# A mixture-of-experts up-projection on two row halves of the array, and idle products at other places

**Profile.** How to read it: one execution, slowest core, us unless ns; L and a number is a source line. 1 busy time by engine, 2 the same in 40 slices (tenths; PEclk the granted TensorE clock), 3 DMA queues, 4 the chain that set the end, 5 groups by cost and what they waited for, 6 DMA issues and landing times.

```text
span 158.8 us, 6745 instructions
## 1 busy us (share of the span) xinstructions
PE 142.8 (90%) x2854; PEld 125.6 (79%) x2854; DVE 121.5 (77%) x337; ACT 100.4 (63%) x294; POOL 20.3 (13%) x43
## 2 busy tenths in 40 slices
PE   6979978989924899999999999999699999999884
PEld 2648736656513799999999999999599999898783
DVE  0136999996985999999999999999896725654532
ACT  2426175584634999999999999999596121403411
POOL 7976303320000000000000000000001110101000
PEclk9999999999995579999999999999955558999999
DMA  5992000000000000000000000000000000000000
GB/s 153 339 289 50 0 2 4 0 6 0 4 0 0 4 4 4 4 4 0 0 4 0 0 0 0 0 6 4 4 2 0 4 0 0 8 12 0 8 8 4
DMA packets 2320, 3.70 MB, mean 23 GB/s; under 512 B 902, under 2 KB 1277, under 8 KB 2302
## 3 DMA queue, kind: packets, MB, share of 16 engines
q1 hardware_dynamic: 1808, 2.63, 5.9%
q10 hardware_dynamic: 494, 0.80, 1.6%
HBM read 3.30 MB, written 0.14 MB: 22 GB/s over the span
## 4 chain that ended last, share of the span: by engine, by line
DVE 47%; PE 31%; issue 9%; DMA 5%; ACT 4%; ACTq 1%; DVEq 0%; POOL 0%; POOLq 0%
DVE bd L261 11%; DVE qbd L261 10%; PE ps L1116 8%; PE ps L1142 6%; PE ps L1171 6%; DVE x L717 5%; DVE q L727 5%; DMA p<-p_dram 5%; DVE score L631 2%; PE ps L945 2%; DVE hidm L842 2%; PE ps L897 1%; PE ps L877 1%; PE ps L1157 1%; ACT kT L389 1%
## 5 line engine op out<-in xcount | busy, mean ns | idle before, releaser
L410 ACT ACTIVATE bd<-x,cst 119x272 f16<-119x272 f16 (+1 forms) x63 | 30.7, 531 | 0.7 <-DVE x L711 0.2
L261 DVE TENSOR_TENSOR bd<-x,blocks 119x1360 f16<-119x1360 f16 (+1 forms) x35 | 29.4, 839 | 0.0
L1044 PE MATMUL ps<-q,qbd 119*128 119x34 f16 (+1 forms) x960 | 29.1, 178 | 0.0
L1044 PE MATMUL ps<-x,bd 119*128 119x34 f16 (+1 forms) x960 | 28.0, 180 | 0.5 <-DVE bd L261 0.5
L1044 PEld LDWEIGHTS ps<-x,bd 119*128 119x128 f16 (+1 forms) x960 | 27.4, 97 | 1.0 <-DVE bd L261 0.9
L1044 PEld LDWEIGHTS ps<-q,qbd 119*128 119x128 f16 (+1 forms) x960 | 27.5, 96 | 0.0
L410 ACT ACTIVATE qbd<-q,cst 119x272 f16<-119x272 f16 (+1 forms) x54 | 26.4, 534 | 0.3
L261 DVE TENSOR_TENSOR qbd<-q,blocks 119x1360 f16<-119x1360 f16 (+1 forms) x30 | 25.2, 839 | 0.0
L543 ACT ACTIVATE hid<-ps 128x476 f32<-128x476 f32 (+1 forms) x10 | 5.3, 534 | 21.2 <-PE ps L1142 21.2
L351 POOL TENSOR_TENSOR rstd<-powarg,exponent 119x1 f32<-119x1 f32 (+1 forms) x5 | 2.8, 551 | 107.6 <-DVE powarg L810 107.6
L1029 PE MATMUL ps<-units,times 119*128 119x170 f16 (+1 forms) x60 | 14.3, 239 | 1.6 <-DVE x L711 1.5
(11 more groups left out here) (134 smaller groups left out, 239.9 us busy)
## 6 DMA issues: line engine op xcount, KB each, us to landing
x_sb<-x_l_dram SPq DMA_DIRECT2D x4, 357.0 KB, 6.4
p<-p_dram SPq DMA_DIRECT2D x2, 256.0 KB, 8.6
p<-p_dram ACTq DMA_DIRECT2D x1, 320.0 KB, 7.3
cst<-cst_dram ACTq DMA_DIRECT2D x1, 303.5 KB, 4.3
x_sb<-x_l_dram SPq DMA_DIRECT2D x1, 204.0 KB, 8.5
p<-p_dram SPq DMA_DIRECT2D x1, 192.0 KB, 2.6
p<-p_dram ACTq DMA_DIRECT2D x1, 130.5 KB, 6.1
out_dram<-res SPq DMA_DIRECT2D x4, 29.8 KB
```

The costliest lines, as they stand in the source:

```text
L261: return engine_tt(dst[r, t, :, :, 0:n * ROWS].rearrange("p s h (g c) -> p (s h) g c", c=ROWS), src[r, t].rearrange("p s h c -> p (s h) c" ...
L410: last = nc.scalar.activation(dst[r, t, :, :, ROWS * g:ROWS * g + ROWS].rearrange("p s h c -> p (s h) c"), src[r, t].rearrange("p s h c -> ...
L1044: last = mm(out, spread_parts[r, t, i, k, :], parts[r, t, :, k, :], start=False, stop=(k == HEADS - 1 and i + j == 2))
```

**Timings so far.**

- time, median of 3 runs: 161.14 us (160.84 to 161.23)
- the profiled execution: 160.61 us, its span 158.8 us
- PE busy in the span: 142.8 us (90%)
- PEld, DVE, ACT, POOL busy: 125.6, 121.5, 100.4, 20.3 us
- mean granted TensorE clock: 0.914

**Computes.**

```python
h = patches @ W.T + b                                   # 32 images x 16 tokens, 64 features
xn = layernorm(layernorm(h)) * ln_g + ln_b              # and padding of 112 zero rows for each image
attn2_inv = pinv(attn2)                                 # six iterations of four products each
out = attn1 @ attn2_inv @ (attn3 @ v) + conv33(v)
h = h + layernorm(h) + out @ w_out + b_out
z = layernorm(h)                                        # no gain, no bias: a row's 64 features sum to 0
mask = one_hot(top_k(z @ Wg + bg, 2)).sum(-2)           # (tokens, 8)
hid = gelu(einsum('td,edh->teh', z, W1) + b1)           # 8 experts, 64 -> 128, the up-projection
y = einsum('teh,ehd->ted', hid, W2) + b2                # the down-projection
return h + einsum('ted,te->td', y, mask)
```

**Patch.** The normalised row sums to zero, so its last feature is the negative sum of the other 63. The weights of the gates and of the up-projection therefore become rows 0 to 62 minus the last row (one subtraction on GpSimd, wz minus wlast), and the bias takes the 64th row, against a feature that is always 1. A row of the array half is thus 64 long; the normalised row is written twice side by side, so that one transpose puts it on partitions 0 to 63 and on 64 to 127, and experts 0 to 3 are contracted on the lower row half, experts 4 to 7 on the upper one, in turn, into two PSUM banks. The up-projection of a tile is now one run of eight products ahead of turn_picks, and it waits for both gelus of the tile before; gelu itself is unchanged. The loads of the weights change accordingly. Idle products (stream) now stand in the last tile of gram (9 and 5), between the steps of the peak (4 and 7), and behind the third mix_of (6, with no wait); those of keep_streaming are gone.

```diff
@@ -111,8 +111,6 @@
         woutbd = v128("woutbd").rearrange("p (c n) -> p c n", c=2)
         w2 = v128("w2").rearrange("p (e d) -> p e d", e=EXPERTS)
         wqk = v65("wqk", 128).rearrange("p (c m) -> p c m", c=4)
-        wg = v65("wg", 128)
-        w1 = v65("w1", 128).rearrange("p (e h) -> p e h", e=EXPERTS)
         toep = v119("toep").rearrange("p (h c) -> p h c", h=HEADS)
         ident = const("ident")
 
@@ -165,7 +163,10 @@
         mixbd = sb("mixbd", [RMAX, TILES, HEADS, RMAX])
         farl = sb("farl", [128, RMAX], BF16)
         farr = sb("farr", [128, 4, RMAX], BF16)
-        zn = sb("zn", [RMAX, TILES, D])
+        zn = sb("zn", [RMAX, TILES, 2, D])
+        PAIR = EXPERTS + EXPERTS // 2 * HIDDEN
+        wz = sb("wz", [2 * D, PAIR])
+        wlast = sb("wlast", [2 * D, PAIR])
         zT = sb("zT", [128, TILES, RMAX])
         gate = sb("gate", [RMAX, EXPERTS])
         ahead = sb("ahead", [RMAX, 2, EXPERTS, EXPERTS])
@@ -201,6 +202,7 @@
         tokw_loaded, wv_loaded, p65_loaded = sem("tokw_loaded"), sem("wv_loaded"), sem("p65_loaded")
         p119_loaded, cst_loaded, ffn_loaded = sem("p119_loaded"), sem("cst_loaded"), sem("ffn_loaded")
         bias_loaded, tokb_loaded = sem("bias_loaded"), sem("tokb_loaded")
+        wz_loaded, wz_ready = sem("wz_loaded"), sem("wz_ready")
         stored = sem("stored")
 
         wvo_done, emb_done, xt_done, k_done, q_done, v_done = (sem(n) for n in (
@@ -271,12 +273,12 @@
         block = ctx.enter_context(nc.Block())
 
 
-        fills = [("exponent", exponent[:], -0.5), ("xnT", xnT[:], 0.0), ("p65", p65[D:, :], 0.0),
+        fills = [("exponent", exponent[:], -0.5), ("xnT", xnT[:], 0.0), ("p65", p65[D:, 0:col65["wg"][0]], 0.0),
                  ("wvo", wvo[D:, :], 0.0), ("units", units[:, :, 0, :], 0.0), ("units", units[:, :, HEADS + 1, :], 0.0), ("kT", kT[:], 0.0),
                  ("peaks", peaks[:], 0.0), ("ones2", ones2[:], S ** -0.5), ("zero", zero[:], 0.0),
                  ("bd", bd[:, 0:TILES - 1, :, :, RMAX:], 0.0), ("bd", bd[:, TILES - 1, :, :, R[-1]:], 0.0),
                  ("b2", b2[:], 0.0), ("pickT", pickT[:], 0.0), ("pickTb", pickTb[:], 0.0),
-                 ("zT", zT[D:, :, :], 0.0), ("zT", zT[D:D + 1, :, :], 1.0),
+                 ("zn", zn[:, :, :, D - 1:D], 1.0), ("wz", wz[D:, 0:EXPERTS], 0.0), ("wlast", wlast[:], 0.0),
                  ("qbd", qbd[:, 0:TILES - 1, :, :, RMAX:], 0.0), ("qbd", qbd[:, TILES - 1, :, :, R[-1]:], 0.0)]
 
         def filled(name):
@@ -290,11 +292,17 @@
                 sp.dma_start(x_sb[:, cols], x_in[:, cols]).then_inc(x_in_sem[t], 16)
             sp.dma_start(p119[:, D:], p119_in[:, D:]).then_inc(p119_loaded, 16)
 
-            sp.dma_start(p65[0:D, col65["w1"][0]:], p65_in[0:D, col65["w1"][0]:]).then_inc(ffn_loaded, 16)
             sp.dma_start(p128[:, col128["w2"][0]:], p128_in[:, col128["w2"][0]:]).then_inc(ffn_loaded, 16)
-            sp.wait_ge(pool_setup, filled("p65"))
-            bias_row = slice(col65["wg"][0], n65)
-            sp.dma_start(p65[D:D + 1, bias_row], p65_in[D:D + 1, bias_row]).then_inc(bias_loaded, 16)
+
+            first = slice(col65["wg"][0], col65["w1"][0] + EXPERTS // 2 * HIDDEN)
+            second = slice(col65["w1"][0] + EXPERTS // 2 * HIDDEN, n65)
+            for rows, cols, at in ((0, first, 0), (D, second, EXPERTS)):
+                sp.dma_start(wz[rows:rows + D - 1, at:], p65_in[0:D - 1, cols]).then_inc(wz_loaded, 16)
+                sp.dma_start(wz[rows + D - 1:rows + D, at:], p65_in[D:D + 1, cols]).then_inc(wz_loaded, 16)
+            sp.wait_ge(pool_setup, filled("wlast"))
+            for rows, cols, at in ((0, first, 0), (D, second, EXPERTS)):
+                sp.dma_start(wlast[rows:rows + D - 1, at:], p65_in[D - 1:D, cols].broadcast_to(
+                    [D - 1, cols.stop - cols.start])).then_inc(wz_loaded, 16)
             sp.wait_ge(pool_setup, filled("b2"))
             sp.dma_start(b2[0:EXPERTS, :], b2_in).then_inc(bias_loaded, 16)
             for t in range(TILES):
@@ -316,7 +324,7 @@
                                         ALU.pow).then_inc(rstd_ready, 1)
 
 
-            group_ends = [filled("pickTb"), filled("zT"), len(fills)]
+            group_ends = [filled("pickTb"), filled("wlast"), len(fills)]
             for n in range(group_ends[0]):
                 fill(n)
 
@@ -344,6 +352,10 @@
                     rstd_of(s + 1)
                 if s >= 1:
                     base_of(s - 1)
+
+            pool.wait_ge(pool_setup, filled("wz"))
+            pool.wait_ge(wz_loaded, 6 * 16)
+            nc.gpsimd.tensor_tensor(wz[:, :], wz[:, :], wlast[:, :], ALU.subtract).then_inc(wz_ready, 1)
 
             for t in range(TILES):
                 r = slice(0, R[t])
@@ -555,7 +567,7 @@
 
             def z_out(t):
                 act.wait_ge(zt_done, t + 1)
-                nc.scalar.copy(zT[0:D, t, 0:R[t]], bank(B_MISC, D, R[t])).then_inc(zT_ready, 1)
+                nc.scalar.copy(zT[:, t, 0:R[t]], bank(B_MISC, 2 * D, R[t])).then_inc(zT_ready, 1)
 
             nc.scalar.activation(warm[:, :], exponent[:, :], ACT.Gelu)
             spread_mix(3)
@@ -811,8 +823,10 @@
 
             def normalise_h2(t):
                 r = slice(0, R[t])
+                if t == 0:
+                    dve.wait_ge(pool_setup, filled("zn"))
                 dve.wait_ge(rstd2_ready, t + 1)
-                ts(zn[r, t, :], h2[r, t, :], moments[r, t, 0:1], rstd[r, t, 0:1], ALU.subtract, ALU.mult
+                ts(zn[r, t, :, 0:D - 1], h2[r, t, None, 0:D - 1].broadcast_to([R[t], 2, D - 1]), moments[r, t, 0:1], rstd[r, t, 0:1], ALU.subtract, ALU.mult
                    ).then_inc(zn_ready, 1)
 
             def choose(t):
@@ -959,6 +973,8 @@
                     pe.wait_ge(gram_read, t)
                 pe.wait_ge(xnT_ready, min(t + 3, TILES))
                 pe.wait_ge(qk_ready, 5 * min(t + 2, TILES))
+                if t == TILES - 1:
+                    stream(5, B_K)
                 pe.wait_ge(abd_ready, t + 1)
                 pe.wait_ge(abd_act_ready, t + 1)
                 for k in range(HEADS):
@@ -978,6 +994,12 @@
                         last = mm(ps[:, B_AT + t % 2, at:at + ROWS], bd[r, t, part, k, :], unit16[r, :],
                                   start=True, stop=True)
                 last.then_inc(at_done, 1)
+
+            def stream(n, b):
+
+                for _ in range(n):
+                    mm(bank(b, 128, 3 * 128), times[:, 0, :], times[:, :, :].rearrange("p n c -> p (n c)"),
+                       start=True, stop=True)
 
             def keep_clock_up(n):
 
@@ -999,6 +1021,9 @@
                 if 1 <= s <= TILES:
                     scores(s - 1)
 
+                if s == TILES + 1:
+                    pe.wait_ge(setup_done, 8)
+                    stream(9, B_K)
                 if s >= 2:
                     gram(s - 2)
                     turn_a(s - 2)
@@ -1008,13 +1033,13 @@
             pe.wait_ge(peak_ready, 1)
             nc.tensor.transpose(bank(B_PEAK, 2, RMAX), peak[:, :], ident[0:RMAX, 0:RMAX]
                                 ).then_inc(peakT_done, 1)
+            stream(4, B_K)
             pe.wait_ge(peakd_ready, 1)
             mm(bank(B_PEAK, RMAX, 2), ones2[:, :], peakd[:, :], start=True, stop=True).then_inc(peakb_done, 1)
+            stream(7, B_K)
             pe.wait_ge(v_ready, TILES)
             pe.wait_ge(at_ready, TILES)
             pe.wait_ge(pool_setup, filled("qbd"))
-
-            pe.wait_ge(setup_done, 8)
 
             def times_unit(t, n, parts):
 
@@ -1091,20 +1116,13 @@
                                   start=(i == 0), stop=(i == 1))
                 last.then_inc(mix_done, 1)
 
-            def keep_streaming(n):
-
-                for _ in range(n):
-                    mm(bank(B_ITER(TILES - 1), 128, 3 * 128), times[:, 0, :], times[:, :, :].rearrange("p n c -> p (n c)"),
-                       start=True, stop=True)
-
             for t in range(TILES - 1):
                 second_square(t, TILES * (ITERS - 1) + t + 1, 4)
             mix_of(0)
             second_square(TILES - 1, TILES * ITERS, 4)
             mix_of(1)
             mix_of(2)
-            pe.wait_ge(xl_ready, (ITERS + 1) * TILES)
-            keep_streaming(4)
+            stream(6, B_ATT)
 
             def attention(t):
                 r = slice(0, R[t])
@@ -1121,27 +1139,32 @@
                 pe.wait_ge(zn_ready, t + 1)
                 if t >= 1:
                     pe.wait_ge(pickT_ready, 2 * t)
-                nc.tensor.transpose(bank(B_MISC, D, R[t]), zn[0:R[t], t, :], ident[0:R[t], 0:R[t]]
-                                    ).then_inc(zt_done, 1)
+                nc.tensor.transpose(bank(B_MISC, 2 * D, R[t]), zn[0:R[t], t].rearrange("p s d -> p (s d)"),
+                                    ident[0:R[t], 0:R[t]]).then_inc(zt_done, 1)
 
             def gates(t):
                 if t == 0:
-                    pe.wait_ge(bias_loaded, 32)
-                    pe.wait_ge(ffn_loaded, 32)
```

(26 more changed lines are left out.)

**Effect.** Run time went up by 8.2%.

The kernel after takes 174.63 us (median, 173.24 to 174.98), against 161.18 us for the kernel before timed beside it: 1.0817 times as long, 95% interval 1.0779 to 1.0856. The forecast was 156.0 us.

A forecast was written before the change was run, and what follows sets the result against it. The prediction took TensorE on a slow clock to bound the stretch at the first attention, then VectorE's chain once the clock holds. Sum: 1.2 + 1.6 + 0.9 + 1.1 + 0.3 = 5.1 us, so 156.0 us, range 152.8 to 159.2.

The forecast's parts named there:

- the faster up-projection: Experts' up-projection: with a held clock, three attentions and the slow up-projection would give 6 us; VectorE's chain limits this to 1.6 us.
- a risk that the clock would fall again later: Stretch after attention(0): VectorE's chain bounds it, TensorE goes idle again and may lose the clock; gain counted as 1.6 us.
- The rival: Up-projection: row halves don't overlap, sixteen passes take 2.1 us, clock falls as before, about 163 us; slower overall 0.07.
- the sixteen overlapped passes: Up-projection of a tile: if the passes of the two row halves overlap, sixteen take about 1.1 us.
- the earlier attention: Attention(0) no longer stands behind the last iterate and 0.92 us of idle products: about 1.2 us earlier.
- a held clock: Stretch from attention(0): each attention saves about 1.45 us if the clock holds, but VectorE's chain bounds it; counted 1.6 us.
- around the peak: Around the peak, idle products sent into the waits keep the clock faster: about 0.9 us.
- The order: Second half of up-projection ahead of turned picks: 1.1 us in tiles 3 and 4; later gelus leave 0.3 us in 1 and 2.

**Why the prediction was wrong.**

**The clock.** The prediction expected the half-clock stretch of the last stage to be shortened by idle products, and took for granted that the clock would come back afterwards as it had before, in tile 0 of the experts: its sum counts the faster up-projection as a gain only. That step failed. It is the main cause: on row halves the up-projection of tile 0 is over in about 2.0 us at half clock instead of 3.5 us, and behind that shorter run TensorE's clock no longer came back from 1.2 to 2.4 GHz. The four later tiles then ran wholly at half clock, with 3.46 us for the attention or the down-projection of a tile of 119 rows instead of about 1.9 us. That costs 12.97 us from the first down-projection to the last and 0.88 us in the last, against a lead of 1.43 us: +12.4 us of span. With the row halves and the new order of the up-projection, the idle products left where they were, the kernel took 174.14 us; with only the idle products moved it took 160.31 us; with both moved idle products and new order but full rows, 161.57 us. So it is the row halves, and neither the order nor the idle products, that lose the clock. With the eight row-half products issued twice in every tile it took 163.74 us, 10.9 us less than with them issued once, though it does more work.

**What had been seen and not read on.** The slices of before show the clock returning at 131 to 135 us (the granted clock is 0.50 from 131 to 132 us and 0.81 in the next), and the trace shows what TensorE had just done: the full-row up-projection, 126.84 to 130.75 us, the picks, and the first part of the down-projection. The prediction read the up-projection's rows for its price only. It asked what would make the clock fall, and did not ask what had made it rise and whether the change takes that away. It did name a risk that the clock would fall again later, but priced it as a smaller gain.

**The rival.** The prediction's strongest way to slower was that the row halves would not overlap. They do overlap: two passes on different halves start 0.01 us apart, and sixteen take about 2.0 us at half clock and 1.1 us at full clock, where full rows take 3.5 and 1.8 us. The Trainium skill's page "TensorEngine Tiling (Array Packing)", section "Key Properties", says that tiles execute weight loads and products in parallel; the trace agrees. So the slowdown came by the success of the part whose failure had been feared. The estimate of about 1.1 us for the sixteen overlapped passes was right.

**Idle products.** Their gain was forecast at 3.7 us (1.2 for the earlier attention, 1.6 for a held clock, 0.9 around the peak). Moved alone they gave about 0.6 us of time (ratio 0.9963, 0.9928 to 0.9997). Which term was mis-sized is seen when the traces are counted from the same product ahead of the first moved one, at 42.09 us before and 43.36 us with only the idle products moved. From there the first iteration begins 0.3 us sooner, the first attention 1.43 us sooner and the last down-projection 1.59 us sooner. So the peak gave 0.3 us where 0.9 was forecast, the earlier attention 1.1 of 1.2, and the held clock 0.2 of 1.6. The spans of the two traces differ by only 0.3 us, because the second is 1.27 us later already at that product, ahead of any moved one; the cause of that is open, and the same product stands at 41.94 to 43.47 us in the traces of the other kernels. The clock does hold around the peak and through the first attention, but that attention is followed by waits of 1.09 and 1.06 us for ScalarE and VectorE, and the clock falls at 119 to 120 us instead of 115. The prediction had seen that VectorE's chain would bound the stretch, and counted too much all the same.

**The order.** Moving the second half of the up-projection ahead of the turned picks was to save 0.55 us in tiles 3 and 4 and 0.15 us in tiles 1 and 2, 1.4 us in all. At full clock the row halves in that order gave -0.24 and -0.34 us in tiles 3 and 4, and cost 0.34 and 0.33 us in tiles 1 and 2: nothing in sum. In tile 1 the gates, the attention and the products up to the first gelu took 0.14, 0.09 and 0.19 us longer than with full rows, and the way from there to the down-projection was only 0.09 us shorter. The term was mis-sized at that way: ScalarE does a whole gelu, 0.55 us, ahead of the copy of the turned picks, and since all products now end together that gelu starts only then, where it had run beside the second half. With full rows in the new order the kernel took 161.57 us, 1.3 us more than in the old order with the same idle products.

**Switching.** The prediction had no term for going between full rows and row halves. The first row-half product behind full-row ones took 0.30 us where the next took 0.10 us, and the gates 0.30 us instead of 0.16. The Trainium skill's page "TensorEngine Tiling (Array Packing)", section "Key Properties", says that a change of the tiling mode drains the array; the extra 0.14 and 0.20 us agree with it, but no run here shows that the drain is what they are.

What stays open: with the row-half products issued twice in tile 0 alone, six runs of one kernel took 160 to 162 us, at a mean granted clock of 0.952 to 0.964, and five took 175 to 177 us, at 0.839 to 0.843; with three times, all four took 162 to 165 us; with the products once, none of 14 was below 173.2 us. More products in that place made the return more frequent, from none of 14 to six of eleven; four runs of three times are too few to tell that it is surer still. What settles it in a single run was not found. Whether the halves fail for their shorter run alone, or also because a product on half of the rows counts for less, stays open too: full rows in the new order, 3.5 us in tile 0, ended at 160.6 to 164.6 us in all of eight runs, the doubled halves, 3.7 us in tile 0 alone, below 163 us in six of eleven.

**What to carry to other kernels.**

Where the profile shows a granted clock that falls and rises, find what TensorE was doing when it rose, and treat that work as part of the path: a change that makes it shorter can cost the clock for everything behind it, here 13 us of time for 1.5 us saved in each up-projection at half clock. Price a faster TensorE stage at both levels of the clock before counting its gain. When several products are merged ahead of a hand-over to another engine, look at what that engine's queue puts first, since the overlap that the split gave can be lost.

**What the runs showed of the hardware that was not expected.**

A TensorE that the profile shows as busy all the time need not get its clock back: from 131 to 140 us of the kernel after it worked without a break in the trace, on attention, row-half products and down-projection, at 0.50 throughout. In the kernel before it was so for longer, from 116 to 132 us, ahead of the return. The Trainium skill's page "TensorE: Matmul & The Clock Gate", section "What's actually happening", says that activity releases the throttle; the traces agree that it came back behind the longer up-projections, and show that a full busy share in the profile alone doesn't tell that it will.

One and the same kernel can end 15 us apart from run to run on this: 160 to 162 us or 175 to 177 us, with the row-half products issued twice in tile 0.
